# Block transposes of attention heads placed ahead of the attention or one slot later, the search for lone nodes one slot earlier, and another order in the last three slots

## The edit

A moved head is turned ahead of DVE's part of the attention in slots of kind 0 and 2 (`turned_ahead`); the second moved head of a slot of kind 0 is turned a slot later, in kind 1, after the attention, and the one that was turned there comes at the end of that slot. The finding of lone nodes (a reduction and two small operations) leaves `make_masks` in kind 0 for the end of the masks' work in kind 2 (`find_lone`). The rows of targets are stored from a part of `prob0` and no more from `blocks`, and `scores` in the slot behind waits for that store. From the third last slot on the order is another: heads 106 and 108 are turned by blocks, 109 and 112 go from DVE to ACT and 111 from ACT to DVE, the last attention is not interleaved with a head, and the sum of a finished graph and `keep_masks` stand elsewhere.

```diff
 def moved(q):
-    return q < LAST_HEADS - 2 * HEADS + 3 and q % HEADS in BY_BLOCKS and q >= HEADS
+    return HEADS <= q < LAST_HEADS - HEADS - 2 and q % HEADS in BY_BLOCKS
...
+def turned_ahead(g):
+    return [q for q in turned(g) if moved(q)][:1] if g % 3 != 1 else []
...
 def turned_behind(g):
-    return [q for q in turned(g)[1:] if moved(q)]
+    return [q for q in turned(g - 1) + turned(g) if moved(q)][-2:] if g % 3 == 1 and g > 1 else []
...
-            return prob0[0:HEADS, 0, :] if graph == GRAPHS - 1 else blocks[0:HEADS, 0, :]
+        targets_out_sb = prob0[0:HEADS, 0:N // D, D:2 * D]
...
 SP, a slot:
+                for q in turned_ahead(g):
+                    move(q)
...
-                for q in turned_behind(g)[1:]:
-                    move(q)
                 if begun(g) is not None:
                     sp.wait_ge(s_x1, begun(g) + 1)
                     load_x0(begun(g) + 1)
                     first_rows(begun(g), made_before(g + 1))
-                    if begun(g) + 3 < GRAPHS:
-                        load_x(begun(g) + 3)
+                for q in turned_behind(g)[1:]:
+                    move(q)
+                if begun(g) is not None and begun(g) + 3 < GRAPHS:
+                    load_x(begun(g) + 3)
...
 DVE, make_masks:
-                v.tensor_scalar(mask0[s][:], adj_sb[:], 0.0, -BIG, ALU.is_le, ALU.mult)
-                v.tensor_reduce(lone[s][:], adj_sb[:], AX.X, ALU.max).then_inc(s_dch, 1)
...
+            def find_lone(s):
+                dve.wait_ge(s_adj, c("adj", 16))
+                v.tensor_reduce(lone[s][:], adj_sb[:], AX.X, ALU.max).then_inc(s_dch, 1)
...
-            def scores(graph, l):
+            def scores(graph, l, begun=None):
+                if begun is not None:
+                    dve.wait_ge(s_rowst, 16 * (begun + 1))
...
 DVE, turn_blocks:
-                dve.wait_ge(s_rowst, 16 * begun_by(q))
...
 DVE, a slot:
-                scores(graph2, l2)
+                scores(graph2, l2, opened(g))
...
+                for q in turned_ahead(g):
+                    turn_blocks(q)
                 attention(graph2, l2, *new[1:2])
                 for q in turned_behind(g)[:1]:
                     turn_blocks(q)
...
                 elif g > 3 and g % 3 == 2:
                     keep_masks(g // 3 % 2)
+                    if g // 3 + 2 < GRAPHS:
+                        find_lone(g // 3 % 2)
...
 DVE, the last slots:
+            turn_blocks(first - 3)
             head_made(second)
-            for t in range(T):
-                turned_out(first - 1, t)
             fed_forward(GRAPHS - 1, 0)
+            turn_blocks(first - 1)
             head_made(third)
-            for t in range(T):
-                turned_out(first, t)
...
 PE, the last slots:
-            for t in range(T):
-                turn(None, t, u)
-                turn(third, t)
-                attend(GRAPHS - 1, LAYERS - 1, u, t)
-            attend_heads(first - 1)
+            attention(GRAPHS - 1, LAYERS - 1, UNITS - 2, lambda i: None)
+            for t in range(T):
+                turn(third, t)
             for dt in range(DT):
                 transpose_state(GRAPHS - 1, dt)
-            heads_back(first - 1)
+            attend_heads(first - 1)
...
```

More of the change, by code:

```diff
@@ L246, in xT @@
             return xin[(graph + 1) % 2][:, dt * T // DT:(dt + 1) * T // DT, 0:D]
-        def targets_of(graph):
-            return prob0[0:HEADS, 0, :] if graph == GRAPHS - 1 else blocks[0:HEADS, 0, :]
+        targets_out_sb = prob0[0:HEADS, 0:N // D, D:2 * D]
         def sem(name):
@@ L312, in by_dve @@
         def by_dve(q):
-            return q is not None and (q in (LAST_HEADS - 12, LAST_HEADS - 11) or
-                                      q >= LAST_HEADS - HEADS and q not in (LAST_HEADS - 2, LAST_HEADS + 2))
+            return q is not None and (q == LAST_HEADS - HEADS - 1 or
+                                      q > LAST_HEADS - HEADS and q not in (LAST_HEADS - 2, LAST_HEADS + 2))
         def residual(graph):
@@ L373, in store_rows @@
                 sp.wait_ge(s_rows, graph + 1)
-                sp.dma_start(rows_dram[graph], targets_of(graph)).then_inc(s_rowst, 16)
+                sp.dma_start(rows_dram[graph].rearrange("h (a d) -> h a d", d=D), targets_out_sb).then_inc(s_rowst, 16)
                 sp.wait_ge(s_rowst, 16 * (graph + 1))
@@ L571, in targets_out @@
                 act.wait_ge(s_rowsT, graph + 1)
-                if graph < GRAPHS - 1 and moves(graph * HEADS):
-                    act.wait_ge(s_left, 16 * BLOCKS * moves(begun_with(graph)))
-                nc.scalar.copy(targets_of(graph), av1[0:HEADS, :]).then_inc(s_rows, 1)
+                nc.scalar.copy(targets_out_sb, av1[0:HEADS, :].rearrange("h (a d) -> h a d", d=D)).then_inc(s_rows, 1)
             for t in range(T):
@@ L661, in _ @@
                     exponential(q, t)
+            for q in (first, second):
+                for t in range(T):
+                    turned_out(q, t)
             head_rows(first - 5)
-            for t in range(T):
-                turned_out(second, t)
             for t in range(T):
@@ L669, in _ @@
                 probabilities(t)
-                turned_out(third, t)
             for t in range(T):
@@ L677, in _ @@
                 transposed(dt, LAYERS - 1)
+            for t in range(T):
+                score(third + 2, t)
+            for t in range(T):
+                exponential(third + 2, t)
             head_rows(first - 1)
-            for q in (third + 2,):
-                for t in range(T):
-                    score(q, t)
-                for t in range(T):
-                    exponential(q, t)
             for f in range(FT):
@@ L689, in _ @@
                 else:
[L690 to L695, removed]
+                    turned_out(third + 1, f - T)
+            for t in range(T):
+                exponential(third + 3, t)
+            for t in range(T):
+                score(third + 4, t)
+            for t in range(T):
+                exponential(third + 4, t)
             for h in range(third + 4, GRAPHS * HEADS):
@@ L750, in block @@
                     return m[:, t, t * P:(t + 1) * P]
-                dve.wait_ge(s_adj, c("adj", 16))
-                v.tensor_scalar(mask0[s][:], adj_sb[:], 0.0, -BIG, ALU.is_le, ALU.mult)
-                v.tensor_reduce(lone[s][:], adj_sb[:], AX.X, ALU.max).then_inc(s_dch, 1)
[L755 to L758, removed]
+                v.tensor_scalar(mask0[s][:], adj_sb[:], 0.0, -BIG, ALU.is_le, ALU.mult).then_inc(s_dch, 1)
                 dve.wait_ge(s_dch, c("dch"))
@@ L771, in make_masks @@
                 dve.wait_ge(s_dch, c("dch"))
+            def find_lone(s):
+                dve.wait_ge(s_adj, c("adj", 16))
+                v.tensor_reduce(lone[s][:], adj_sb[:], AX.X, ALU.max).then_inc(s_dch, 1)
+                dve.wait_ge(s_dch, c("dch"))
+                v.tensor_scalar(lone[s][:], lone[s][:], 0.0, 0.5, ALU.is_le, ALU.subtract).then_inc(s_dch, 1)
+                dve.wait_ge(s_dch, c("dch"))
+                v.tensor_scalar(lone[s][:], lone[s][:], 2 * BIG, None, ALU.mult).then_inc(s_dch, 1)
+                dve.wait_ge(s_dch, c("dch"))
             def keep_masks(s):
@@ L1007, in _ @@
             dve.wait_ge(s_idn, 3)
+            find_lone(0)
             make_masks(0)
@@ L1027, in _ @@
             attention(0, 0)
+            find_lone(1)
             make_masks(1)
@@ L1095, in _ @@
             dve.sem_inc(s_passed, 1)
-            scores(GRAPHS - 1, LAYERS - 1)
+            scores(GRAPHS - 1, LAYERS - 1, GRAPHS - 2)
+            first_targets(1)
+            for t in range(T):
+                first_exponents(t)
+            graph_begins(GRAPHS - 2)
             heads_out(first - 5)
-            first_targets(1)
-            graph_begins(GRAPHS - 2)
+            head_made(third + 1)
+            attention(GRAPHS - 1, LAYERS - 1, third + 2)
             for t in range(T):
[L1101 to L1106, removed]
+                turned_out(third, t)
             heads_out(first - 1)
+            times_gain(GRAPHS - 1, LAYERS - 1)
+            head_made(third + 3)
+            plus_bias(GRAPHS - 1, LAYERS - 1)
             graph_sum(GRAPHS - 3)
-            head_made(third + 3)
-            times_gain(GRAPHS - 1, LAYERS - 1)
-            plus_bias(GRAPHS - 1, LAYERS - 1)
+            head_made(third + 4)
+            keep_masks(1)
             graph_out()
-            head_made(third + 4)
-            for t in range(T):
-                turned_out(third + 1, t)
             for t in range(T):
@@ L1120, in _ @@
             head_made(third + 5)
-            keep_masks(1)
             head_made(third + 6)
-            for t in range(T):
-                turned_out(third + 3, t)
             fed_forward(GRAPHS - 1, 1)
@@ L1127, in _ @@
             first_network_ends(GRAPHS - 1)
-            for h in range(third + 4, GRAPHS * HEADS):
+            for h in range(third + 3, GRAPHS * HEADS):
```

(23 more changed lines are left out.)

## The program it belongs to

```python
for l in range(3):                       # first network
    si, sj = x @ attn_w[l, :d], x @ attn_w[l, d:]
    scores = leaky(si[:, :, None] + sj[:, None, :] + attn_b[l])
    attn = softmax(where(mask, scores, -inf))          # mask: adjacent, or the node itself
    h = layernorm(x + attn @ x, g1[l], beta1[l])
    x = layernorm(h + gelu(h @ W1[l] + b1[l]) @ W2[l] + b2[l], g2[l], beta2[l])
x = layernorm(x_in + x)
# second network: 8 heads of 32 features, mask: adjacent (a lone node sees all nodes)
xh = heads(x @ W_proj)
scores = leaky(a_src[:, :, :, None] + a_dst[:, :, None, :] + b_att)
out = relu(softmax(where(A > 0, scores, -1e30)) @ xh)
return layernorm(x + out)
```

## The kernel as it stood

| what | value |
| --- | --- |
| median of 3 runs | 2483.02 us |
| the profiled execution's own time, its span | 2475.52 us, 2473.7 us |
| busy: PE, DVE, ACT, POOL | 2236.5, 1833.3, 1680.1, 190.4 us |
| mean granted PE clock, share of full speed | 0.973 |
| chain that ended last: PE, DVE, ACT, issue | 71%, 19%, 4%, 2% |
| block transposes, stores, loads back of moved heads | 50 loads of 1024 KB, 200 stores of 256 KB; 4.0 us to land for a store, 4.9 for a load |
| a slot of kind 1, then kind 2, on the chain: starts of the `trow` spread | 1246.97, 1293.67, 1340.91 us |
| first matmul of four heads (L1225) at the start of that slot of kind 2 | 1283.88 us |
| last regular slot's end to the end of the span | about 2246 to 2473.7 us |

### Profiler output for the unedited kernel

One profiled execution on the slowest core, in us unless ns is written; L12 is line 12 of the kernel. 1 busy time (PEld: TensorE's weight loads), 2 busy tenths in 40 slices (PEclk: granted clock), 3 DMA queues, 4 the chain that ended last, 5 costly groups with the idle time before them and its releaser, 6 DMA issues.

```text
span 2473.7 us, 32119 instructions
## 1 busy us (share of the span) xinstructions
PE 2236.5 (90%) x10369; PEld 1559.2 (63%) x10369; DVE 1833.3 (74%) x5731; ACT 1680.1 (68%) x3217; POOL 190.4 (8%) x200
## 2 busy tenths in 40 slices
PE   3999988989998998989899998989989899999766
PEld 2767666666675676667667666766766576666443
DVE  5456685687877778787787877778787778877667
ACT  2443478767677776767768676776867687677657
POOL 0010100010000000000000100000010001001000
PEclk9999999999999999999999999999999999999888
DMA  5001212154444524543452453345345434534011
GB/s 206 1 34 52 94 56 86 52 159 148 124 131 120 176 86 141 170 122 121 124 183 86 136 175 120 120 125 174 98 127 177 127 120 114 160 98 137 18 31 39
DMA packets 150642, 282.47 MB, mean 114 GB/s; under 512 B 9128, under 2 KB 81100, under 8 KB 144076
## 3 DMA queue, kind: packets, MB, share of 16 engines
q1 hardware_dynamic: 150476, 280.42, 36.2%
HBM read 219.31 MB, written 61.08 MB: 113 GB/s over the span
## 4 chain that ended last, share of the span: by engine, by line
PE 71%; DVE 19%; ACT 4%; issue 2%; POOL 1%; DMA 1%; SPq 0%; DVEq 0%; POOLq 0%; ACTq 0%
PE ffn L1284 20%; PE av L1201 13%; PE av L1273 11%; PE ffn L1273 10%; PE pT L1183 8%; PE av L1225 4%; DVE blocks L856 2%; DVE prob L794 2%; DVE stats L741 2%; DVE prob L803 2%; POOL rstd L471 1%; PE av L1308 1%; PE av L1260 1%; DVE lone L754 1%; PE trow L1308 1%
## 5 line engine op out<-in xcount | busy, mean ns | idle before, releaser
L1284 PE MATMUL ffn<-w_sb,G 128*128 128x256 f32 x3072 | 726.7, 380 | 3.4 <-ACT G L534 3.4
L1284 PEld LDWEIGHTS ffn<-w_sb,G 128*128 128x128 f32 x3072 | 567.3, 190 | 77.3 <-ACT G L534 3.6
L803 DVE CUSTOM_DVE_ANT_0 prob<-trow,mask 128x512 f32<-128x512 f32 x676 | 438.7, 686 | 75.4 <-PE trow L1162 62.1
L1273 PE MATMUL ffn<-hT,w_sb 128*128 128x512 f32 x768 | 383.7, 629 | 76.3 <-DVE xs L912 75.2
L1273 PE MATMUL av<-hT,w_sb 128*128 128x512 f32 x768 | 369.6, 609 | 0.0
L1183 PEld LDWEIGHTS pT<-ident,prob 128*128 128x128 f32 x1904 | 239.4, 143 | 171.4 <-issue 123.7
L471 POOL TENSOR_TENSOR rstd<-veps,mhalf 128x4 f32<-128x4 f32 x127 | 171.7, 1352 | 2244.9 <-DVE veps L737 2244.9
L516 ACT ACTIVATE prob<-prob,nm 128x512 f32<-128x512 f32 x480 | 340.6, 714 | 0.1
L510 ACT ACTIVATE prob<-prob,s 128x512 f32<-128x512 f32 x484 | 330.1, 714 | 5.7 <-DVE nm L810 5.7
L1183 PE MATMUL pT<-ident,prob 128*128 128x128 f32 x1904 | 292.2, 278 | 45.9 <-DVE prob L861 16.6
L1273 PEld LDWEIGHTS ffn<-hT,w_sb 128*128 128x128 f32 x768 | 146.1, 201 | 227.4 <-issue 180.2
(11 more groups left out here) (165 smaller groups left out, 2719.9 us busy)
## 6 DMA issues: line engine op xcount, KB each, us to landing
w_sb<-in_L_gnn_W SPq DMA_DIRECT2D x92, 1024.0 KB, 9.5
blocks_dram<-blocks SPq DMA_DIRECT2D x200, 256.0 KB, 4.0
prob<-blocks_dram SPq DMA_DIRECT2D x50, 1024.0 KB, 4.9
trow<-rows_dram SPq DMA_DIRECT2D x128, 256.0 KB, 3.2
adj_sb<-in_adj SPq DMA_DIRECT2D x16, 1024.0 KB, 7.4
xin<-in_x SPq DMA_DIRECT2D x16, 512.0 KB, 6.3
x0r<-in_x SPq DMA_DIRECT2D x16, 512.0 KB, 8.3
out<-o SPq DMA_DIRECT2D x15, 512.0 KB, 6.5
```

Source lines behind the costliest of these rows:

```text
L803: return v.tensor_tensor_reduce(out=out_[:, t, :], in0=targets, in1=mask[:, t, :], scale=1.0, scalar=LEAST, op0=ALU.add, op1=ALU.max, accu ...
L1273: last = te.matmul(ff1[f % len(ff1)][:], w1_sb[:, weights_of(g) % STAGES, dt, f * P:(f + 1) * P], hT[:, dt, :], start=dt == 0, stop=dt == ...
L1284: last = te.matmul(ffn[part][:, at:at + D], G[:, f, t * P:(t + 1) * P], w2_sb[:, weights_of(g) % STAGES, f, :], start=f == 0, stop=f == FT ...
```

## Timing with the edit

The kernel now needs 5.2% less time.

The changed kernel takes 2352.97 us (median of 8 runs, 2351.23 to 2354.52) against 2483.01 us (8 runs, 2478.53 to 2488.27): a ratio of 0.9476, 95% interval 0.9465 to 0.9486, so 130 us less. The prediction was 2378 us, in a range of 2352 to 2425: the direction is right, the time is at the fast edge of the range. The profiled execution takes 2353.26 us.

A forecast was written before the change was run, and what follows sets the result against it. DVE's unbroken run in slots of kind 0 was taken to leave PE short of work; the terms -91 - 15 + 6 - 5 = -105 gave 2378 us, between 2352 and 2425.

The forecast's parts named there:

- VectorE's run: In slots of kind 0, two transposes and the lone nodes' reduction leave it: 7.2 us per graph, about 91 us gained.
- Where the moved work went: Transposes mostly fill 1.87 us idle ahead of attention and fit a 3.87 us wait in kind 1; kind 2 swaps work.
- The late load: Before the matmuls of four heads: 20.3 us wait read as a head turned too late in kind 2; 15 us gained.
- The price in transfers: For the head now turned in kind 1 and the new wait on the row store: 0.5 us per graph, 6 us lost.
- The way to a slower kernel: Head's transfer, crowded by other loads, lands 8 us late in every kind 2 slot: about 2492 us; chance of slower 0.03.
- The end: In the reordered tail of the kernel: set at 5 us gained.

## Afterwards

### Why the prediction was right in direction and low in size

The main cause of the 130 us: before the change, VectorE's work in one slot of every three was an unbroken run from the end of the attention to the next target row, longer than TensorE's work there, and the change took two block transposes and the search for lone nodes out of that run. The slot fell from 51.2 to 44.2 us, 84 us over 12 graphs and 4.4 in the last one. The prediction was 105 us less: 91 from this run, 15 from a late load, 5 at the end, and 6 set against them. Put back alone, the search made the kernel 48.7 us slower than the changed one and the two transposes 62.4; a head's transpose in the slot before, put back behind the attention, made it 22.1 slower; all three together 119.2. The single figures add to 133.2, since with the search put back alone TensorE's clock also fell in 8 of 12 slots behind the long one (48.2 us instead of 46.5): about 35 of the 48.7 us are VectorE's run.

- **VectorE's run.** The prediction took 7.2 us per graph out of the run by adding durations, and 91 us in all. The slots show 7.0 each and 90.6 us in all: 84.0 in 12 graphs, 4.4 in the last slot, and 2.2 ahead of the first full graph, where the search left one more slot (45.4 us before, 42.5 after, 45.5 with the search put back alone). This step holds. It holds since the run is still the limit afterwards: TensorE still waits about 1.4 us for the target row in such a slot. Had the cut gone below TensorE's own work, the rest of it would have brought nothing.
- **Where the moved work went.** The prediction said it would fit into idle time, and it did: the transpose ahead of the attention stands where VectorE idled 1.87 us, and the one in the slot after left 0.21 us of a wait of 3.87. The search, moved to the slot ahead of the long one, left that slot at the 45.3 us that it takes without the search.
- **The late load.** The wait of 20.3 us before the matmuls of four heads was read as a moved head that arrives late, though the profile named no engine. With that head turned late again the wait came back at 19.9 us, and the head's load, issued at 1141.34 us with 4.8 to land, is there 0.2 us before TensorE starts. The sign and the mechanism were right, the term was too small: 15 us were predicted, the slots gave 21.2. All of the wait went; the prediction gave no reason for taking only part of it.
- **The price in transfers.** The prediction set 6 us for the head that now has less time to come back and for the wait on the row store. It cost 0.9 us, one wait in one slot: the load lands at about 1226.3 us, 1.2 before TensorE wants it, and the row store's 0.47 us on VectorE stand in front of 1.93 us of idle time. The way to a slower kernel, that this load lands 8 us late in every slot, did not come about.
- **The end.** 5 us gained were predicted by a guess. The trace gives 4.8 us behind the last of these slots; with all three moves undone 9.7 us of gain remain by the medians, which also hold what the row store is worth; the traces show 3.9 of them at the end. The size was a guess that came out.
- **What was missing.** The sum had no term for TensorE's clock. In the trace before, 4 of 12 slots behind the long run took 48.2 us instead of 46.5, since the clock granted to TensorE had fallen in TensorE's wait for the target row; after the change none does so, and the only long one (47.5) holds a wait of 0.9 us for a load. With TensorE kept busy by throwaway transposes, the kernel before became 8.6 us faster. In the slot of the long run itself the fallen clock costs nothing, since VectorE ends that slot: it stays at 51.2 us with TensorE kept busy.

In the kernel before, the granted share is 0.50, the lower of the two levels (1.2 GHz), in 3 us behind one such wait of 2.23 us (the clock is the third number from the end):

```profile
955.00:958.00 3.00, 3.00 (x7) 1.46 (x6) 3.00 (x8) 0.00 (x0) 0.00 (x0) 0.50 1.01 414
```

The next 3 us have 0.99, with TensorE busy throughout. It is not the same each time: with the search put back alone, two slots with the same wait of 2.23 us went different ways, the four matmuls behind it taking 3.15 us in one and 1.88 in the other. The Trainium skill, "TensorE: Matmul & The Clock Gate", section "Part 1: The HAM clock gate", says that the throttled state is the default and activity lifts it, and that the number of slow matmuls at a kernel's start differs from run to run. The rise from 0.50 to 0.99 agrees with the first; the difference seen here is between slots of one run.

Of the 25 us by which the prediction was off, the traces show about 6 in the late load, 5 in the price that did not come and 7 in the clock's slots, less about half a us that VectorE's run and the end gave less than predicted. The remaining 7.7 us lie between the traces and the medians: the profiled execution of the kernel before was 7.5 us faster than its median. A lower clock in the other runs is the likely reason: 17 other runs of the kernel before had a mean granted clock of 0.966 to 0.972, each below the 0.973 of that execution, at 2476.14 to 2487.72 us. With TensorE kept busy the same kernel had 0.981 to 0.985 in its six runs, at 2470.49 to 2476.39. How much of the 7.5 us the clock makes is not shown, since among the 17 the time follows it only loosely.

### What to carry to other kernels

Where one engine's unbroken run ends a stage, add up the durations of what leaves the run: here that gave 91 us against 90.6 measured. It can be trusted as long as the run is still the limit afterwards and the work finds idle time where it goes. Work that starts a transfer belongs as early as its input allows: a transpose of 2.3 us that only changed places inside its slot was worth 22 us, through the load behind it. Removing waits of TensorE gave a second gain here through its clock in the stage that follows, 1.65 us in each of 4 slots; it was sized by filling the waits with throwaway work in the kernel as it was.

### What the runs showed of the hardware

- The granted clock of TensorE fell after short waits: with the search put back alone, behind waits of 1.62 and 2.23 us with 6.3 us of work between them, its share was 0.80 and then 0.63 in two windows of 3 us, and four matmuls took 3.15 us instead of 1.88. One such fall lengthened the slot by 1.65 us (48.18 less 46.53).
- It is not the same each time: with the same waits, 8 of 12 slots had the fall and 4 had none. With 32 transposes of about 0.11 us put into the waits, all but one of 12 slots took 46.54 us; the odd one, at 46.97, holds a wait of 0.35 us for a load.
